# First cross attention: the twelve spectrum products all on VectorE in an interleaved order, none on GpSimd

## What was changed

GpSimd loses its six spectrum operations for each batch, and the semaphore that counted them. VectorE does twelve operations for each batch where it did six, in two groups of six at the same two places in the fourth pair. Before, each VectorE operation of a triple was followed by a wait for its own end. Now the first four of a group have no wait between them; the subtraction waits for the first two, the addition for the first four, and the second group starts behind a wait for the first one. TensorE's inverse transform waits for one counter, where it waited for two.

```diff
-            def z_imag(b, q):
-
-                pool.wait_ge(g_emptied, AA.at(b + 1, ("dft", 2 * q + 1)))
-                if not (isinstance(b, int) and b == 0):
-                    pool.wait_ge(g_full, AA.at(b, ("inv", 1)))
-                at = 3 * q
-                if q:
-                    pool.wait_ge(z_pool, b * 6 + at)
-                pool.tensor_tensor(Zf[:, 2 + q], Xf[:, q], kf[:, 2 + q], ALU.mult).then_inc(z_pool, 1)
-                pool.tensor_tensor(zt[:, 1], Xf[:, 2 + q], kf[:, q], ALU.mult).then_inc(z_pool, 1)
-                pool.wait_ge(z_pool, b * 6 + (at + 2))
-                pool.tensor_tensor(Zf[:, 2 + q], Zf[:, 2 + q], zt[:, 1], ALU.add).then_inc(z_pool, 1)
...
-                    if has_back(it) and j == UP - 1:
-                        for q in range(2):
-                            z_imag(it - 1, q)
...
                     if i % 2 == 0:
-                        pe.wait_ge(z_done, it * 6 + (3 * (i // 2) - 3))
-                        pe.wait_ge(z_pool, it * 6 + (3 * (i // 2) - 3))
+                        pe.wait_ge(z_done, it * 12 + (6 * (i // 2) - 6))
...
-            def z_real(b, q):
-                link = Link(dve, z_done, b * 6 + 3 * q)
+            def z_part(b, q):
+                done = b * 12 + 6 * q
                 dve.wait_ge(g_emptied, AA.at(b + 1, ("dft", 2 * q + 1)))
                 if not (isinstance(b, int) and b == 0):
                     dve.wait_ge(g_full, AA.at(b, ("inv", 1)))
-                link(V.tensor_tensor(Zf[:, q], Xf[:, q], kf[:, q], ALU.mult))
-                link(V.tensor_tensor(zt[:, 0], Xf[:, 2 + q], kf[:, 2 + q], ALU.mult))
-                link(V.tensor_tensor(Zf[:, q], Zf[:, q], zt[:, 0], ALU.subtract))
+                if q:
+                    dve.wait_ge(z_done, done)
+                    dve.sem_inc(on["dve"], 1)
+                xr, xi, kr, ki = Xf[:, q], Xf[:, 2 + q], kf[:, q], kf[:, 2 + q]
+                zr, zi = Zf[:, q], Zf[:, 2 + q]
+                V.tensor_tensor(zr, xr, kr, ALU.mult).then_inc(z_done, 1)
+                V.tensor_tensor(zt[:, 0], xi, ki, ALU.mult).then_inc(z_done, 1)
+                V.tensor_tensor(zi, xr, ki, ALU.mult).then_inc(z_done, 1)
+                V.tensor_tensor(zt[:, 1], xi, kr, ALU.mult).then_inc(z_done, 1)
+                dve.wait_ge(z_done, done + 2)
+                V.tensor_tensor(zr, zr, zt[:, 0], ALU.subtract).then_inc(z_done, 1)
+                dve.wait_ge(z_done, done + 4)
+                V.tensor_tensor(zi, zi, zt[:, 1], ALU.add).then_inc(z_done, 1)
...
-                        between = {2: lambda: z_real(it - 1, 0), 3: lambda: z_real(it - 1, 1)}
+                        between = {2: lambda: z_part(it - 1, 0), 3: lambda: z_part(it - 1, 1)}
```

More of the change, by code:

```diff
@@ L349, in build @@
         z_done = sem("z_done")
-        z_pool = sem("z_pool")
         y_done = sem("y_done")
@@ L1068, in dft_piece @@
                     if i == 0 and not (isinstance(it, int) and it == 1):
-                        act.wait_ge(z_done, it * 6 - 6)
-                        act.wait_ge(z_pool, it * 6 - 6)
+                        act.wait_ge(z_done, it * 12 - 12)
                     empty(it, ("dft", i), Xf[:, q, :], TP, D)
```

## What the kernel has to compute

```python
def s4d(x, log_dt, A_re, A_im, C_re, C_im, D_skip):
    ...
    Kf = jnp.fft.rfft(K, n=n, axis=-1)
    xf = jnp.fft.rfft(x, n=n, axis=1)
    y = jnp.fft.irfft(xf * Kf.T[None], n=n, axis=1)[:, :L]
    return y + x * D_skip

def _L0_xattn_ref(x_text, x_vision, ...):
    ...
    topv, topi = jax.lax.top_k(scores, K_TOP)        # 32 of 750, for each of 4 heads and 224 rows
    probs = jax.nn.softmax(topv, axis=-1)
    ...
    x = layernorm(x_text, g_norm_in, b_norm_in)
    x = x * (1.0 + mod_gate * scale_in) + mod_gate * shift_in
    y = s4d(x, log_dt, A_re, A_im, C_re, C_im, D_skip)
    y = y * (1.0 + mod_gate * scale_out) + mod_gate * shift_out
```

## Baseline

| | before |
|---|---|
| time, median of 3 runs | 3174.48 us (3173.11 to 3175.78) |
| the profiled execution's own time | 3170.87 us |
| its span in the profile | 3169.1 us |
| VectorE busy, 350 to 906 us (from the first back's products to the end of the last front) | 523.11 of 556.00 us |
| TensorE, ScalarE, GpSimd busy in that stretch | 395.81, 217.98, 327.73 us |
| VectorE and GpSimd busy, 906 to 971 us (the last step, a back alone) | 16.26 and 39.05 of 65.00 us |
| granted TensorE clock in these two stretches, share of full speed | 0.83 and 0.87 |

### Its profile

The page is one execution under the profiler, slowest core; times in us unless marked ns, Lnnn a source line. Parts: engine busy times, 40 slices in busy tenths (PEclk is TensorE's granted clock), DMA queues, the critical chain, the costliest instruction groups (busy, mean ns, idle before and its releaser), DMA issues.

```text
span 3169.1 us, 35008 instructions
## 1 busy us (share of the span) xinstructions
PE 2627.9 (83%) x10980; PEld 1561.6 (49%) x10980; DVE 1550.8 (49%) x3275; ACT 1004.9 (32%) x2020; POOL 707.4 (22%) x560
## 2 busy tenths in 40 slices
PE   5375767776677999996999999999888999999785
PEld 2353433433333444434776667766555555555443
DVE  7949999999951100112222232322055444444566
ACT  1014343444422112103453344532132233333442
POOL 2423665656652211221000000000032110000003
PEclk9556788888888999996999999999999999999898
DMA  5000110000012000011000000001010100000001
GB/s 158 0 32 31 31 31 30 31 22 23 15 76 101 9 6 6 12 62 54 1 1 0 0 0 0 0 0 62 23 53 33 53 16 16 16 16 0 1 1 47
DMA packets 39692, 84.37 MB, mean 27 GB/s; under 512 B 3896, under 2 KB 14776, under 8 KB 38568
## 3 DMA queue, kind: packets, MB, share of 16 engines
q1 hardware_dynamic: 39592, 83.21, 7.9%
HBM read 79.53 MB, written 3.67 MB: 26 GB/s over the span
## 4 chain that ended last, share of the span: by engine, by line
PE 59%; issue 18%; DVE 17%; ACT 2%; POOL 2%; DMA 1%; DVEq 1%; SPq 0%; ACTq 0%; POOLq 0%
PE psum L1556 7%; PE psum L1677 7%; PE psum L1666 6%; PE psum L1543 6%; PE psum L1829 4%; PE psum L1802 4%; PE psum L1597 3%; DVE arena L1938 3%; PE psum L1747 2%; PE psum L1771 2%; PE psum L1606 2%; PE psum L1724 2%; PE psum L1821 2%; PE psum L1382 2%; PE psum L1811 2%
## 5 line engine op out<-in xcount | busy, mean ns | idle before, releaser
L1556 PE MATMUL psum<-arena 128*112 128x512 f32 x512 | 223.7, 597 | 0.7 <-ACT arena L1137 0.7
L1677 PE MATMUL psum<-arena 128*112 128x512 f32 x512 | 222.3, 592 | 0.6 <-ACT arena L1162 0.6
L1666 PE MATMUL psum<-arena 128*128 128x224 f32 x1024 | 204.4, 359 | 0.0
L1666 PEld LDWEIGHTS psum<-arena 128*128 128x128 f32 x1024 | 193.8, 192 | 8.7 <-issue 6.1
L998 ACT ACTIVATE arena<-psum 112x512 f32<-112x512 f32 (+4 forms) x192 | 100.7, 559 | 304.8 <-PE psum L1481 97.4
L2153 DVE TENSOR_TENSOR arena<-psum,X 112x512 f32<-112x512 f32 x16 | 11.1, 692 | 378.4 <-PE psum L1556 378.4
L1543 PE MATMUL psum<-arena 128*128 128x448 f32 x512 | 193.2, 539 | 0.8 <-ACT arena L1129 0.8
L1300 ACT ACTIVATE arena<-arena 112x750 f32<-112x750 f32 x128 | 116.8, 913 | 205.5 <-DVE arena L2312 205.5
L2312 DVE CUSTOM_DVE_ANT_0 arena<-psum,arena 112x750 f32<-112x750 f32 x128 | 114.8, 934 | 131.8 <-PE psum L1747 131.8
L2077 DVE MATCH_REPLACE8 arena<-arena 112x750 f32<-112x750 f32 x192 | 176.0, 924 | 0.0
L1269 ACT ACTIVATE arena<-psum 128x375 f32<-128x375 f32 (+3 forms) x176 | 87.5, 501 | 266.7 <-PE psum L1802 94.4
(11 more groups left out here) (261 smaller groups left out, 4907.4 us busy)
## 6 DMA issues: line engine op xcount, KB each, us to landing
arena<-in_ctxT SPq DMA_DIRECT2D x16, 1125.0 KB, 5.4
arena<-in_ctx SPq DMA_DIRECT2D x8, 1125.0 KB
arena<-in_L_xattn_W SPq DMA_DIRECT2D x1, 4096.0 KB, 12.2
arena<-in_L_ffn_up_wT SPq DMA_DIRECT2D x1, 4096.0 KB, 12.4
arena<-in_L_ffn_down_wT SPq DMA_DIRECT2D x1, 4096.0 KB, 13.3
X<-in_x SPq DMA_DIRECT2D x4, 896.0 KB, 10.2
arena<-in_L_xattn_W SPq DMA_DIRECT2D x1, 3584.0 KB, 12.6
arena<-in_x SPq DMA_DIRECT2D x16, 224.0 KB, 2.5
```

The lines of the kernel that those rows point to most:

```text
L1556: mm = pe.matmul(psum[0:TP, 4 + t % 2, :], gT[:, k, t * TP:(t + 1) * TP], w2[:, k, :], start=k == 0, stop=k == KH - 1)
L1666: mm = pe.matmul(psum[:, bank, j * S:(j + 1) * S], wup[:, k, m * 128:(m + 1) * 128], hTb[:, k, :], start=k == 0, stop=k == KD - 1)
L1677: mm = pe.matmul(psum[0:TP, bank, :], gTb[:, k, t * TP:(t + 1) * TP], wd0[:, k, :], start=k == 0, stop=k == KH - 1)
```

## Measured

About level: a run takes 0.35% more time than it did.

| | before | changed |
|---|---|---|
| median of 10 runs | 3173.87 us (3171.03 to 3176.39) | 3184.49 us (3181.44 to 3188.96) |
| ratio to before, 95% interval | | 1.0035 (1.0025 to 1.0044) |
| the profiled execution's own time, span | 3170.87, 3169.1 us | 3183.7, 3181.9 us |

The change made the kernel slower by 10.6 us between the medians, a ratio of 1.0035. The two profiled executions are 12.8 us apart by their spans; 10.7 us of that lie in the stage of the first cross attention, and the other 2.1 us behind it, where the kernels are the same. The table cuts that stage at the first spectrum product of a step; its end is GpSimd's first instruction behind it (L604 before, L603 after).

A forecast was written before the change was run, and what follows sets the result against it. VectorE was taken to set the pace in the first cross attention, with gaps on GpSimd. Six batches +18, the seventh +1 and the last step -1.5 gave about +17 us: 3191; predicted 3190 us, range 3174 to 3200.

The forecast's parts named there:

- Six operations without GpSimd take 4.1 us, so the exchange as such is even: First cross attention, VectorE: six products at 0.69 us replace a triple plus drain, 0.1 us less per batch.
- The head add moves into the first group: GpSimd's head add, no longer behind its six products, starts when ScalarE's scaling ends and blocks one product up to 1.6 us.
- The mask adds move into the second group and each blocks an operation for up to 1.6 us: GpSimd's mask adds for the next batch move from 720.46 to about 716.8, each blocking one VectorE product.
- the 3.0 that were forecast: Net loss per batch, in us, from the head add and two mask adds each blocking one VectorE product.
- This holds for six batches: The net loss of about 3.0 us per batch comes in six batches of the first cross attention: +18 us.
- the strongest way to the other side: Unsynchronised VectorE products keep GpSimd out; shorter groups save 0.6 us per batch, 1.5 at the end: 3168 us; faster 0.15.
- Step 7 loses 1 us, the last step gains 1.5 us: Seventh batch, without mask adds: +1 us; last step, six products of about 1.63 us become twelve of 0.69: -1.5 us.
- 18 + 1 - 1.5: Terms in us: six batches +18, the seventh without mask adds +1, the last step -1.5; sum about +17.

## Afterwards

### Why the prediction was right, and where it was not

The forecast was slower, 3190 us in a range of 3174 to 3200; the kernel took 3184.49 us, against 3173.87 before. The main cause is the one that was forecast. With its six spectrum operations gone, GpSimd does its mask adds for the next batch 3.6 us after the scaling on ScalarE ends, in the middle of VectorE's second group of products, and the two engines exclude each other there. In the loop's steps that group takes 6.6 to 6.8 us instead of 4.05, +13.5 us in five steps. With the mask adds held back until the group was done, and nothing else altered, the groups took 3.7 to 3.8 us and the kernel 3166.09 us, 7.8 us less than before the change (ratio 0.9978, 0.9969 to 0.9988). So the six added operations cost no more than the collisions with GpSimd's products that they replaced; what costs is where GpSimd's adds land.

Step by step:

- *Six operations without GpSimd take 4.1 us, so the exchange as such is even.* Mis-sized, to the cautious side: in the changed kernel operations that wait for nothing start 0.60 us apart, not 0.69, so a group takes 3.61 us, and the first groups of the five loop steps gained 4.4 us together.
- *The head add moves into the first group.* Wrong in the loop. In the step that the forecast was read from, the scaling now ended at 721.64 and the add started at 721.72, behind the group's end at 721.34, since the group is shorter than was assumed and the scaling came 3.9 us after the group's start and not 3.2.
- *The mask adds move into the second group and each blocks an operation for up to 1.6 us.* Right in steps 2 to 6: they start 2.2 us into the group, the fifth operation takes 2.25 us and the sixth 2.00, where 0.68 is the undisturbed time. The net of both groups was +1.3 to +2.1 us in these steps, against the 3.0 that were forecast.
- *This holds for six batches.* It held for five. In step 1, written out and not in the loop, VectorE kept GpSimd out: the mask adds took 4.92 us instead of 3.25 and each group 3.6 us. The stretch from that step's first product to the next step's became 1.1 us shorter. It is the mechanism that the forecast named as the strongest way to the other side (operations back to back keep GpSimd out, with 3168 us), and where it acts in every step the change is a gain: with the loop's steps written out the changed kernel took 3153 us and the kernel before 3169 us (single runs). Only 8.7 of the 15.6 us between them in the stage lie in the groups of products; where the rest comes from isn't settled.
- *Step 7 loses 1 us, the last step gains 1.5 us.* Measured: 0.2 us and 1.8 us shorter. The forecast took all six products of the last step at 1.63 us, 9.8 us in all, and the twelve at 8.3; from the first product to the last one's end they took 9.5 us before and 7.7 us after.
- *Not forecast:* +4.7 us in the first film product of steps 3 to 6 (VectorE's first multiplication by the modulation factors, in the third pair). The head add ahead of it now begins 0.3 us before it and not 1.7 us, so the product waits: 1.9 us instead of 0.7. The shift comes from TensorE. Its 36 matmuls on the attention weights, ahead of the film products, took 9.86 us in step 5 where they took 8.51. From their start to the film product 35.44 us passed before and 35.45 us after, and from their end to the head add 25.25 us in both, so the head add lost against the film product just what the matmuls took longer. They ran with a lower granted clock, as the view by stretches shows for step 5 (columns: stretch, its length, busy time and count of TensorE's matmuls, of its weight loads, of VectorE, of ScalarE, of GpSimd, granted clock, DMA share, GB/s). The kernel before:

```profile
652.00:661.00 9.00, 8.87 (x40) 8.17 (x42) 8.04 (x16) 0.88 (x2) 3.80 (x3) 0.83 0.00 1
```

and the changed kernel:

```profile
658.00:668.50 10.50, 10.13 (x38) 9.25 (x40) 9.07 (x19) 0.92 (x3) 4.05 (x3) 0.71 0.00 1
```

The stretch ran at a granted clock of 0.71 of full speed and not 0.83: the matmuls began at the lower of the clock's two levels (1.2 GHz) and went on at the upper one (2.4 GHz) after 2.9 us before, and after 5.7 us in the changed kernel. In both, TensorE had stood idle for over 7 us shortly before. Why the clock rose later isn't settled. A second group still later, behind the mask adds, gave 8.60 us for the same matmuls, so the lateness of that group by itself is not it.

In sum, 18 + 1 - 1.5 was forecast and 10.7 us measured in the stage: +13.5 in the second groups, -4.4 in the first groups and +4.7 in the film products of the loop, -1.1 in step 1, -0.2 and -1.8 in the last two, and small differences elsewhere. That the sum came out near the forecast is in part luck: the groups of the loop's steps cost 9.1 us where five times 3.0 were forecast, and 4.7 us came from a place that the forecast didn't name.

The Trainium skill, in "SBUF — State Buffer", section "Who interferes with whom", says that VectorE with two inputs in SBUF and GpSimd take turns under an exclusive lock, that the one which issues first has it for its whole instruction and that the other is fully blocked. By that rule the 2.25 us of the fifth operation are the rest of a mask add and its own 0.68, and the trace of the loop's steps agrees. Step 1 does not: the head add started at 356.23 and took 3.76 us, while three VectorE operations that started after it (356.47, 357.07, 357.68) each ran in 0.69 us.

### What to carry to other kernels

Work taken off an engine that is not the bottleneck pulls everything behind it in its queue forward; ask what those instructions will then run beside. When VectorE and GpSimd both work on two operands in SBUF, a collision can cost the one that loses nearly the other's whole instruction (a product took 2.25 us instead of 0.68 beside an add of 1.78), so place the helper's work beside the bottleneck's one-input passes (beside these the mask adds took their 3.25 us and each replacement its 0.92), by a wait if need be: one wait on GpSimd turned a loss of 10.6 us into a gain of 7.8 us. And give VectorE's operations no wait that the data don't need: with a wait after each one the same twelve operations cost 17.4 us more.

### What the runs showed of the hardware

- VectorE's multiplications and additions of 112x512 f32 start 0.60 us apart without a wait for the one just before, and 0.72 us apart with one. A group of six that way took 3.61 us; the same six with a wait behind each take 4.5 us where nothing disturbs them.
- A run of such operations without gaps kept a GpSimd add that started during it out until the run was over (3.76 us instead of 1.78, and 4.92 instead of 3.25 for two) in every written-out step in which that came about, and did not in the steps of a hardware loop, where the add came in ahead of the fifth and sixth operation, those that wait with a register's value. A semaphore increment in the queue at the same two places, written out, didn't let it in (3152.48 us, groups of 3.6 us). That the register is the reason was not shown, nor on which engine's side the loop matters.
- VectorE stood for 3 us at each of the four turns of the loop before the change and after (2.93 to 3.22 us, at the first maxima of the next step). With the steps written out these waits were gone, but the stage of the kernel before became only 5.1 us shorter.
